# B and C of a unit of a selective scan read by one transfer each, with new orders of work

## What was changed

The four transfers that read B of a unit, each into 32 partitions, become one into all 128, and likewise the four that read C. The source of one is now a pattern of 4 state groups x 32 repeats x 1500 elements. The semaphores of B and C grow by 16 for a unit and not by 64. The lists that order the work of PE, ACT, DVE, POOL and the transfers are laid out anew, with the same entries.

```diff
@@ -67,87 +67,82 @@
 
 
 BEFORE = {
-    'pe': [('warm', 521), ('warm', 533), ('warm', 352), ('warm', 312), ('mean', 0), ('warm', 513), ('gvar', 0),
+    'pe': [('warm', 521), ('warm', 533), ('warm', 352), ('warm', 312), ('mean', 0), ('gvar', 0), ('warm', 513),
         ('warm', 517), ('warm', 467), ('warm', 507), ('warm', 385), ('warm', 525), ('cen', 0), ('wdt',), ('var', 0),
-        ('warm', 529), ('warm', 531), ('mean', 1), ('warm', 344), ('gvar', 1), ('x', 0), ('x', 1), ('brep', 3),
-        ('brep', 0), ('dt', 1), ('dt', 0), ('bc', 0), ('brep', 1)],
+        ('mean', 1), ('warm', 529), ('warm', 531), ('gvar', 1), ('warm', 344), ('x', 0), ('x', 1), ('brep', 3),
+        ('dt', 1), ('dt', 0), ('bc', 0), ('brep', 0), ('brep', 1), ('brep', 2)],
     'act': [('conv', 0), ('gvar', 0), ('conv', 1), ('cen', 0), ('wdt',), ('var', 0), ('gvar', 1), ('x', 0), ('x', 1),
-        ('dt', 1), ('dt', 0), ('bc', 0), ('spread', 0), ('cen', 1), ('spread', 1), ('spread', 3), ('var', 1),
-        ('spread', 2)],
+        ('dt', 1), ('dt', 0), ('bc', 0), ('spread', 0), ('spread', 1), ('cen', 1), ('spread', 2), ('spread', 3),
+        ('var', 1)],
     'pool': [('un', 1), ('skip', 0)],
-    'dve': [('conv', 0), ('mean', 0), ('conv_w', 0), ('prelu', 0), ('conv', 1), ('mean', 1), ('un', 0), ('conv_w', 1),
-        ('prelu', 1), ('brep', 3), ('brep', 0), ('du', 0), ('brep', 1), ('brep', 2), ('du', 1)],
+    'dve': [('conv', 0), ('mean', 0), ('conv_w', 0), ('conv_w', 1), ('prelu', 0), ('conv', 1), ('mean', 1), ('un', 0),
...
-DMAS = [('load', 'w2'), ('load', 'w1'), ('write delta', 1), ('write bc', 0), ('write bc', 1), ('read delta', 1),
-    ('read c', 0), ('read b', 1), ('read c', 1), ('write delta', 2), ('write bc', 3), ('write bc', 2), ('read delta', 2),
-    ('read b', 2), ('read c', 2), ('write delta', 3), ('read delta', 3), ('read b', 3), ('read c', 3), ('write bc', 4), ('write delta', 4),
-    ('read delta', 4), ('read b', 4), ('read c', 4), ('write bc', 5), ('write delta', 5), ('write delta', 6), ('read delta', 5),
-    ('read b', 5), ('read c', 5), ('write bc', 6), ('write delta', 7), ('read delta', 6), ('read delta', 7), ('read b', 6), ('read c', 6),
-    ('write bc', 7), ('write w', 0), ('read w', 0), ('read b', 7), ('read c', 7), ('write w', 1), ('read w', 1), ('write w', 2),
-    ('read w', 2), ('store', 0), ('store', 1), ('store', 2), ('store', 3)]
+DMAS = [('load', 'w1'), ('load', 'w2'), ('write bc', 0), ('write delta', 1), ('write bc', 1), ('read c', 0),
+    ('read delta', 1), ('read c', 1), ('read b', 1), ('write delta', 2), ('write bc', 3), ('write bc', 2),
+    ('read delta', 2), ('write delta', 3), ('read b', 2), ('read delta', 3), ('read c', 2), ('write bc', 4),
+    ('read b', 3), ('write delta', 4), ('read c', 3), ('read b', 4), ('read delta', 4), ('read c', 4),
+    ('write bc', 5), ('read b', 5), ('write delta', 5), ('write delta', 6), ('read delta', 5), ('write delta', 7),
+    ('read delta', 6), ('read delta', 7), ('write bc', 6), ('read c', 5), ('read b', 6), ('write w', 0),
+    ('read c', 6), ('read w', 0), ('write bc', 7), ('read b', 7), ('read c', 7), ('write w', 1), ('read w', 1),
+    ('write w', 2), ('store', 0), ('read w', 2), ('store', 1), ('store', 2), ('store', 3)]
...
@@ -519,16 +515,12 @@
             def read_b(n):
                 sp.wait_ge(bc_out[n], 16)
                 wait(sp, drive_ready, 2 * DG * (n - 1))
-                for k in range(NN):
-                    sp.dma_start(bcrep[ND * k:ND * k + ND, n % 2, 0],
-                                 bc_dram[n, k, 0].unsqueeze(0).to_broadcast([ND, NG, T])).then_inc(b_in[n % 2], 16)
+                sp.dma_start(bcrep[:, n % 2, 0], bc_dram[n, :, 0].unsqueeze(1).to_broadcast([NN, ND, NG, T])).then_inc(b_in[n % 2], 16)
 
             def read_c(n):
                 sp.wait_ge(bc_out[n], 16)
                 wait(sp, weighted, DG * (n - 1))
-                for k in range(NN):
-                    sp.dma_start(bcrep[ND * k:ND * k + ND, n % 2, 1],
-                                 bc_dram[n, k, 1].unsqueeze(0).to_broadcast([ND, NG, T])).then_inc(c_in[n % 2], 16)
+                sp.dma_start(bcrep[:, n % 2, 1], bc_dram[n, :, 1].unsqueeze(1).to_broadcast([NN, ND, NG, T])).then_inc(c_in[n % 2], 16)
 
             def write_weights(n):
 
@@ -1070,7 +1062,7 @@
                 r = n % 2
                 v.wait_ge(du_rep, step + 1)
                 if g == 0 and n:
-                    v.wait_ge(b_in[n % 2], 16 * NN * (n // 2 + n % 2))
+                    v.wait_ge(b_in[n % 2], 16 * (n // 2 + n % 2))
                 half = NG // 2 * T
                 flat = "p a b -> p (a b)"
                 for i in range(2):
@@ -1125,7 +1117,7 @@
                 scan(step)
 
             v.wait_ge(state_ready, 2 * STEPS)
-            v.wait_ge(c_in[(UNITS - 1) % 2], 16 * NN * (UNITS // 2))
+            v.wait_ge(c_in[(UNITS - 1) % 2], 16 * (UNITS // 2))
             last, half = (STEPS - 1) % ST_SLOTS, slice(NG // 2, NG)
             v.tensor_tensor(states[:, last, half], states[:, last, half], bcrep[:, (UNITS - 1) % 2, 1, half], ALU.mult)\
              .then_inc(weighted_last, 1)
@@ -1178,7 +1170,7 @@
 
                 n = step // DG
                 part = slice(0, NG if step < STEPS - 1 else NG // 2)
-                g.wait_ge(c_in[n % 2], 16 * NN * (n // 2 + 1))
+                g.wait_ge(c_in[n % 2], 16 * (n // 2 + 1))
                 g.wait_ge(state_ready, 2 * step + (2 if step < STEPS - 1 else 1))
                 g.tensor_tensor(states[:, step % ST_SLOTS, part], states[:, step % ST_SLOTS, part], bcrep[:, n % 2, 1, part], ALU.mult)\
                  .then_inc(weighted, 1)
```

More of the change, by code:

```diff
@@ L69 @@
 BEFORE = {
-    'pe': [('warm', 521), ('warm', 533), ('warm', 352), ('warm', 312), ('mean', 0), ('warm', 513), ('gvar', 0),
+    'pe': [('warm', 521), ('warm', 533), ('warm', 352), ('warm', 312), ('mean', 0), ('gvar', 0), ('warm', 513),
         ('warm', 517), ('warm', 467), ('warm', 507), ('warm', 385), ('warm', 525), ('cen', 0), ('wdt',), ('var', 0),
-        ('warm', 529), ('warm', 531), ('mean', 1), ('warm', 344), ('gvar', 1), ('x', 0), ('x', 1), ('brep', 3),
-        ('brep', 0), ('dt', 1), ('dt', 0), ('bc', 0), ('brep', 1)],
+        ('mean', 1), ('warm', 529), ('warm', 531), ('gvar', 1), ('warm', 344), ('x', 0), ('x', 1), ('brep', 3),
+        ('dt', 1), ('dt', 0), ('bc', 0), ('brep', 0), ('brep', 1), ('brep', 2)],
     'act': [('conv', 0), ('gvar', 0), ('conv', 1), ('cen', 0), ('wdt',), ('var', 0), ('gvar', 1), ('x', 0), ('x', 1),
-        ('dt', 1), ('dt', 0), ('bc', 0), ('spread', 0), ('cen', 1), ('spread', 1), ('spread', 3), ('var', 1),
-        ('spread', 2)],
+        ('dt', 1), ('dt', 0), ('bc', 0), ('spread', 0), ('spread', 1), ('cen', 1), ('spread', 2), ('spread', 3),
+        ('var', 1)],
     'pool': [('un', 1), ('skip', 0)],
-    'dve': [('conv', 0), ('mean', 0), ('conv_w', 0), ('prelu', 0), ('conv', 1), ('mean', 1), ('un', 0), ('conv_w', 1),
-        ('prelu', 1), ('brep', 3), ('brep', 0), ('du', 0), ('brep', 1), ('brep', 2), ('du', 1)],
+    'dve': [('conv', 0), ('mean', 0), ('conv_w', 0), ('conv_w', 1), ('prelu', 0), ('conv', 1), ('mean', 1), ('un', 0),
+        ('prelu', 1), ('brep', 3), ('du', 0), ('du', 1), ('brep', 0), ('brep', 1), ('brep', 2)],
 }
@@ L82 @@
     'pe': {
[L83 to L92, removed]
@@ L93 @@
-        11: [('z', 6), ('z', 7)],
-        12: [('evar', 0), ('z', 3), ('x', 7), ('sum', 2), ('dt', 5)],
-        13: [('dt', 6), ('hid', 0, 2)],
-        14: [('hid', 0, 3)],
[L97 to L116, removed]
+        0: [('du', 0), ('spread', 0), ('spread', 1), ('spread', 2), ('cen', 1), ('du', 1), ('spread', 3)],
@@ new lines @@
+        2: [('var', 1)],
+        3: [('x', 2), ('cen', 2), ('x', 3)],
+        4: [('dt', 2), ('bc', 1), ('z', 0), ('cen', 3), ('z', 2)],
+        5: [('dt', 3), ('var', 2), ('sum', 0), ('wo',)],
+        6: [('var', 3), ('z', 1), ('x', 5)],
+        8: [('x', 4), ('z', 5), ('dt', 4), ('z', 3), ('sum', 1)],
+        9: [('bc', 2)],
+        10: [('out', 0), ('z', 4), ('z', 7)],
+        11: [('x', 6), ('z', 6), ('evar', 0), ('x', 7)],
+        12: [('sum', 2)],
+        13: [('dt', 5), ('dt', 6)],
@@ new lines @@
+        14: [('hid', 0, 3)],
+        15: [('hid', 0, 2), ('logit', 0)],
+        16: [('hid', 0, 0), ('hid', 0, 1)],
+        17: [('sum', 3), ('bc', 3), ('dt', 7)],
+        18: [('hid', 0, 5)],
+        20: [('out', 1), ('sum', 4), ('evar', 1)],
+        22: [('hid', 0, 4), ('hid', 1, 5), ('hid', 0, 7)],
+        23: [('exp', 0, 2), ('hid', 0, 6), ('trans', 0)],
+        24: [('exp', 0, 0), ('exp', 0, 1)],
+        25: [('logit', 1), ('sum', 5)],
+        26: [('exp', 0, 3), ('hid', 1, 4), ('hid', 1, 3), ('hid', 1, 0), ('out', 2), ('hid', 1, 2)],
@@ new lines @@
+        27: [('hid', 1, 7)],
+        28: [('hid', 1, 1)],
+        29: [('hid', 1, 6), ('trans', 1), ('evar', 2), ('base', 0), ('sum', 6), ('exp', 1, 1), ('exp', 1, 3)],
```

(54 more changed lines are left out.)

## What the kernel has to compute

```python
h = tok(x)                                   # depthwise conv, norm over the clip, PReLU: (32, 375, 64)
def mamba_block(u, in_w, conv_w, conv_b, xproj_w, dt_w, dt_b, A_log, D, out_w):   # once forwards, once backwards
    x, z = split(u @ in_w.T)                 # 128 channels each
    x = silu(causal_conv(x, conv_w) + conv_b)
    dt, Bm, Cm = split(x @ xproj_w.T)        # B and C: 16 values (states) per token
    delta = softplus(dt @ dt_w.T + dt_b)
    A = -exp(A_log)
    def step(h, inp):                        # over 375 tokens; h has 128 channels x 16 states
        u_t, dt_t, B_t, C_t = inp
        h = exp(dt_t[:, :, None] * A) * h + (dt_t * u_t)[:, :, None] * B_t[:, None, :]
        y = einsum('bdn,bn->bd', h, C_t)
        return h, y
    y = scan(step) + x * D
    return (y * silu(z)) @ out_w.T
h = h + 0.5 * (mamba(layernorm(h)) + reversed(mamba(reversed(layernorm(h)))))
h = h + moe(layernorm(h))                    # 8 experts, GELU, weights of the two best by softmax
```

## Baseline

| what | before |
|---|---|
| time, median of 3 runs | 230.12 us (228.02 to 234.31) |
| profiled execution: its own time | 230.26 us |
| its span, slowest core | 228.4 us (cores: 223.5 to 228.4) |
| PE, DVE, ACT, POOL busy | 79%, 84%, 75%, 58% of the span |
| DVE in the slices from 34 to 183 us | 9 tenths or more in nearly all |
| `bcrep` transfers | 60 of 187.5 KB, median 6.3 us from issue to landing |
| `drep` transfers (delta) | 28 of 187.5 KB, median 4.5 us |
| `bcrep` transfers of the first units: issued | from 31.7 us |
| first and last scan of DVE | starts at 31.7 us, ends at 194.1 us |
| all transfers, whole span | 24.70 MB, mean 108 GB/s |

### Its profile

The page is one execution under the profiler, slowest core; times in us unless marked ns, Lnnn a source line. Parts: engine busy times, 40 slices in busy tenths (PEclk is TensorE's granted clock), DMA queues, the critical chain, the costliest instruction groups (busy, mean ns, idle before and its releaser), DMA issues.

```text
span 228.4 us, 2858 instructions; the slowest of 8 cores (223.5 to 228.4 us)
## 1 busy us (share of the span) xinstructions
PE 180.7 (79%) x778; PEld 88.0 (39%) x778; DVE 192.4 (84%) x262; ACT 170.2 (75%) x289; POOL 133.1 (58%) x66
## 2 busy tenths in 40 slices
PE   6499984679958897876663772999489999989994
PEld 3456331323434353333221321353145534445643
DVE  3675399999999999999999999999999989405461
ACT  3125799999699964999999996289996638565550
POOL 1000002994599977977756643998889988750000
PEclk9755999599988999998895898599956999999998
DMA  5970089705959805965651679108910060050000
GB/s 126 237 191 0 35 133 237 189 0 114 236 141 219 186 0 127 235 162 123 149 136 39 138 162 230 23 2 154 224 28 1 2 135 1 5 138 30 0 20 17
DMA packets 13673, 24.70 MB, mean 108 GB/s; under 512 B 2926, under 2 KB 11098, under 8 KB 13658
## 3 DMA queue, kind: packets, MB, share of 16 engines
q1 hardware_dynamic: 13514, 24.48, 47.0%
q10 hardware_dynamic: 144, 0.03, 0.1%
HBM read 22.36 MB, written 2.15 MB: 107 GB/s over the span
## 4 chain that ended last, share of the span: by engine, by line
issue 37%; PE 31%; ACT 12%; DVE 10%; POOL 8%; POOLq 0%; DVEq 0%; ACTq 0%
PE ps_job L588 21%; PE ps_du L588 7%; POOL states L1183 7%; ACT dec L916 6%; DVE ps_b L1082 6%; DVE states L1098 3%; PE ps_b L588 3%; ACT L775 2%; ACT x_or_prod L781 1%; ACT sz L781 1%; DVE yz L1109 1%; POOL skip L1169 1%; ACT hidden L781 0%; POOL du L1175 0%; ACT weight_t L884 0%
## 5 line engine op out<-in xcount | busy, mean ns | idle before, releaser
L1183 POOL TENSOR_TENSOR states<-states,bcrep 128x1500 f32<-128x1500 f32 (+1 forms) x32 | 105.8, 3320 | 18.6 <-DVE states L1098 17.2
L1098 DVE TENSOR_TENSOR_SCAN states<-dec,ps_b 128x750 f32<-128x750 f32 x64 | 106.3, 1691 | 0.0
L916 ACT ACTIVATE dec<-drep,decay 128x374 f32<-128x374 f32 x112 | 57.3, 595 | 1.8 <-DMA drep<-delta_scratch 1.7
L1082 DVE TENSOR_TENSOR ps_b<-ps_du,bcrep 128x750 f32<-128x750 f32 x64 | 57.1, 925 | 0.8 <-issue 0.5
L775 ACT ACT_TABLE_LOAD x36 | 46.2, 1283 | 1.3 <-PEq L1202 0.7
L588 PE MATMUL ps_du<-du,w_sel_d 128*128 128x375 f32 x64 | 29.3, 550 | 16.2 <-DVE ps_b L1082 13.7
L588 PE MATMUL ps_job<-eun,w_w 128*128 128x375 f32 x52 | 23.3, 566 | 6.7 <-ACT hidden L781 5.4
L1155 POOL TENSOR_TENSOR un<-cen,sq 128x377 f32<-128x377 f32 x3 | 2.9, 981 | 38.2 <-ACT sq L821 38.2
L588 PE MATMUL ps_job<-states,w_sum_n 128*32 128x375 f32 x256 | 21.9, 482 | 2.5 <-POOL states L1183 2.3
L588 PEld LDWEIGHTS ps_du<-du,w_sel_d 128*128 128x128 f32 x64 | 11.5, 203 | 29.2 <-issue 18.2
L588 PEld LDWEIGHTS ps_job<-eun,w_w 128*128 128x128 f32 x52 | 10.7, 222 | 17.6 <-ACT hidden L781 6.9
(11 more groups left out here) (134 smaller groups left out, 228.8 us busy)
## 6 DMA issues: line engine op xcount, KB each, us to landing
bcrep<-bc_scratch SPq DMA_DIRECT2D x60, 187.5 KB, 6.3
drep<-delta_scratch SPq DMA_DIRECT2D x28, 187.5 KB, 4.5
spread_w<-weight_scratch SPq DMA_DIRECT2D x6, 375.0 KB, 5.6
delta_scratch<-delta SPq DMA_DIRECT2D x7, 187.5 KB, 2.3
x_or_prod<-in_x SPq DMA_DIRECT2D x4, 187.5 KB, 4.3
w_w<-in_w SPq DMA_DIRECT2D x1, 512.0 KB, 5.6
bc_scratch<-bc SPq DMA_DIRECT2D x8, 46.9 KB, 2.2
out<-result SPq DMA_DIRECT2D x4, 93.8 KB
```

What stands on the lines that cost most here:

```text
L916: ins = act.activation(dec[:, step % DEC_SLOTS, k * T + 1:k * T + T], drep[:, n % 2, g, seg(r)], ACT.Exp, scale=decay[:, 1, at:at + 1])
L1082: v.tensor_tensor(ps_b[:, part].rearrange("p (a b) -> p a b", b=T), ps_du[:, step % 2, 0:T].unsqueeze(1).to_broadcast([P, NG // 2, T]), bc ...
L1098: v.tensor_tensor_scan(states[:, step % ST_SLOTS].rearrange(flat)[:, part][:, order], dec[:, step % DEC_SLOTS, r + i * half:r + i * half + ...
L1183: g.tensor_tensor(states[:, step % ST_SLOTS, part], states[:, step % ST_SLOTS, part], bcrep[:, n % 2, 1, part], ALU.mult)\
```

## On the chip

Run time went up by 21.6%.

The changed kernel takes 278.69 us (median of 4 runs, 277.54 to 280.3) against 229.86 us before: a ratio of 1.216, 95% interval 1.206 to 1.227, slower by 48.8 us between the medians. The profiled execution took 280.3 us and its span is 278.4 us; cores span 261.7 to 278.4 us.

The account below looks back on a forecast made before the run. It took DVE's scan stage to bound the kernel before, and transfers on four engines after: 205 us of reads from 31.7 us, last C near 237, then 12 us of POOL and 34 us of tail: 283 us, range 243 to 308.

Parts of the forecast that it names:

- Four engines carry the read: Reads of B and C: the source's outermost dimension falls from 32 to 4, so 4 of 16 DMA engines carry each.
- A read takes 12.2 us: B or C of a unit, 768 kB on 4 engines at 15.7 GB/s, takes 12.2 us; both take 24.4 us.
- Transfers back to back set the pace: Scan stage: B, C and delta take 27.5 us a unit against DVE's 20.9; last C lands near 237 us.
- After the last C, 12 us of POOL's products and a tail of 34 us: End of the kernel: about 3.5 POOL products of 3.3 us, then the tail, bring the total to 283 us.
- The new orders move one or two microseconds at most: Reordered lists of engines and transfers: an effect of one or two microseconds at most, lying under the slow reads.
- One transfer saves SP issue time: SP's queue: 45 issues saved, worth one or two microseconds at most together with the new orders.
- DVE's 167 us: Scan stage before the change: 64 products at 925 ns and 64 scans at 1691 ns, 20.9 us a unit.
- at 20 GB/s for an engine: Case in which four engines alone run faster, at 20 GB/s each: kernel time near 245 us.

## Looking back

### Why the prediction was right in direction and size, and where it went wrong

The forecast was 283 us, from 243 to 308; the kernel takes 278.7. The main cause is the one forecast: the source of the single read has an outermost dimension of 4, and only 4 of 16 DMA engines carry it. With the same kernel, the same orders and the same number of transfers and bytes, an outermost dimension of 4, 8 and 16 gives 278.7, 254.8 and 233.4 us, and the DMA's busy share while such reads run is 25.0%, 50.7% and 106.6% (all 16). With 8 and 16 the rows read were not B and C, so these two kernels give times and no results. With the four transfers put back and the new orders kept, the kernel took 232.4 us. The steps of the forecast, one by one:

- Four engines carry the read: right. The Trainium skill, "DMA: Bandwidth & Descriptors", section "Why a DMA increments its semaphore by 16 and not by 1", says the number of engines is the largest up to 16 that divides the outermost dimension of both sides; the shares of three runs agree with it.
- A read takes 12.2 us, from 15.7 GB/s for an engine: near for the first ones. C of unit 0, C and B of unit 1 and one read of delta were issued from 30.0 us and the last had landed at 66.0, 36 us, where 3 x 12.2 + 3.1 = 39.7 was forecast. But the rate is not constant, as the last section shows.
- Transfers back to back set the pace, 27.5 us for a unit against DVE's 20.9, so that the last C lands at 237 us: this step failed, and that the sum came out close is in part luck. The last C landed at 228.3 us, but DVE did not run at the transfers' pace: between 91 and 195 us it never waited for B. In the scan stage it lost its time in four waits for B of 17.0, 11.4, 4.8 and 3.0 us, 4.4 us for decays whose delta was late and 7.1 us for PE, 47.7 us together, where the stage grew by 47.8. At the 104 GB/s that the four engines moved in later stretches a read takes 7.4 us, and two with 3.1 us of delta take 17.9, less than DVE's 20.9: by the forecast's own rule they would have stayed hidden. At 8 engines the reads of B, C and delta need some 16 us for a unit (2 x 6.1 us at 126 GB/s, and 3.4 us), which is under DVE's 20.9, and the kernel is still 21.4 us slower than at 16. What counts is the time at which a given read lands: the buffers have two slots, and reads and small writes stand in one order.
- After the last C, 12 us of POOL's products and a tail of 34 us: the last product with C ended at 243.0 us, 14.7 us after it, and the tail behind the last scan was 36.5 us. Both are within 3 us.
- The new orders move one or two microseconds at most: right for them alone, wrong beside the slow read. With four transfers they cost 2.2 us (232.4 against 230.2). With the one slow transfer, the old orders give 256.6 us and the new 278.7, 22 us more. The trace shows one part of it, 13.5 us: the new order reads C of unit 1 before B of unit 1, and DVE waits 17.0 us for that B and not 3.6. DVE's later waits for B are 7.8 us longer in all, 19.2 against 11.4. Which pairs of transfers cause them was not tried, nor was the exchange of those two reads alone, so this part is read from the traces and not shown by a run.
- One transfer saves SP issue time: mostly true and worth nothing. The issue of one read mostly takes 0.5 us in place of 1.7 to 2.1 for four, on a queue that waits most of the time; but behind two slow reads one issue took 8.4 us.
- Two sums are slightly off. DVE's 167 us adds up instructions that overlap a little; its busy time for them was 163.4 us, 20.4 for a unit. And at 20 GB/s for an engine the forecast's own terms give 239 us, or 243 with delta left at 3.1 us, and not 245.

### What to carry to other kernels

Before merging transfers that replicate data, look at the outermost dimension of both patterns and not at bytes or count: merging four reads of 32 rows into one of 4 x 32 put it on 4 engines and cost 26 us under the old orders and 46 us under the new ones, while one transfer with 16 rows outermost cost about 1 us against the four. No single transfer tried here beat the four: with 16 true rows, which need three more small writes for a unit, the kernel took 245.4 us against 232.4. A mean load below the bound engine's is not enough where buffers have two slots; ask of each transfer what stands ahead of it when it is needed, and what small write will queue behind a large read. An order of transfers that costs 2 us while a read takes an estimated 3.4 us (768 kB at 227 GB/s) can cost 22 us once each takes 12.

### What the runs showed of the hardware that was not expected

The rate of one DMA engine is not fixed. With 16 engines in use it was 14.2 to 15.7 GB/s before. With 4 engines, in the changed kernel, the view by stretches gives this (the last two numbers are the DMA share and GB/s):

```profile
36.00:50.00 14.00, 8.82 (x20) 3.88 (x20) 12.93 (x10) 3.02 (x7) 4.29 (x3) 0.76 0.36 71
53.00:64.00 11.00, 2.45 (x6) 0.69 (x6) 0.00 (x0) 10.94 (x21) 8.13 (x4) 0.50 0.25 104
```

104 GB/s on 4 engines is 26 GB/s for each, in a stretch where two reads are under way and DVE stands still; from 42 to 47 us, at a share of 24.7%, it was 68 GB/s, 17 for each. With 8 engines at 126 GB/s it was 16. At 104 GB/s a read takes 7.4 us, at 68 it takes 11.3. The packets differ: 59 of 103 were under 2 KB from 42 to 47 us, and 5 of 195 from 53 to 64 us. That is not all of it, as on 8 engines 8 of 175 were under 2 KB and the rate was 16. DVE's traffic alone is not it either: from 108 to 112 us, with DVE busy, the four engines moved 104 GB/s. What makes the difference is not settled by these runs.

The clock granted to TensorE was lower as well: the mean granted clock of the slowest core was 0.884 before and 0.797 after, and in the stretch from 53 to 64 us above, where PE was busy for 2.45 of 11 us, it was 0.50, the lower of the two levels (1.2 GHz). The mean of the `ps_du` matmuls went from 550 to 620 ns. I read that as a consequence of the waits: with one transfer of 16 rows outermost, where DVE has no wait for B, it was 0.868 on the slowest core.
